# A graph network in six edge sweeps: four of them taken over two halves of the edge list at once, with a rebuilt softmax and a message pass on three queues

## The chip, the cores and the metric

The kernel runs on one core of a Trainium2 chip. The metric is device time in microseconds (us), median of the runs.

## The reference, cut to what matters

Four layers run one after another over the same 103,125 edges, sorted by destination, and 3,125 nodes of 64 features. Each gathers a row of a node table for every edge and reduces over the edges of one destination.

```python
edge_index = jnp.stack([src, dst])
h = jnp.maximum(_layernorm(x, axis=-1), 0.0)
x = x + _L0_gnn_ref(h, edge_index, ...)      # twice: x + segment_sum(x[src], dst), then a matrix
h = jnp.maximum(_layernorm(x, axis=-1), 0.0)
x = x + _L1_gnn_ref(h, ..., edge_index, edge_type_4)   # twice: msg = H[etype, src] * norm[seg]; segment_sum
h = jnp.maximum(_layernorm(x, axis=-1), 0.0)
x = x + _L2_gnn_ref(h, edge_index, edge_type_8, ...)   # four score columns per edge, softmax over each
                                                       # destination, mean of the four, sum of weighted messages
h = jnp.maximum(_layernorm(x, axis=-1), 0.0)
x = x + _L3_gnn_ref(h, ..., edge_index)                # maximum over each destination's edges
return x
```

## The kernel before

The edge list is padded and cut into 202 blocks of 512 edges. A sweep goes through all blocks: GpSimd gathers 128 rows with one indirect DMA, four of them per block, TensorE turns the block to features x edges, VectorE runs a segmented scan along the edges (a flag of 0 starts a new run), TensorE turns the result back, ScalarE copies it out and stores it in `scan_d`. After a sweep GpSimd gathers from `scan_d` the row in which each node's run ends, and a node stage makes the next table. There are six sweeps: two for the first layer, two for the second (their rows are scaled by a per-edge norm), one for the attention scores, one for the maximum. Between the score sweep and the last one stand a softmax over pieces of the edge list on 104 partitions, and a message pass that loads the stored messages, two blocks at once (block b and block b + 101) on 128 partitions. A ring of 12 blocks lies between GpSimd and its readers. Each of these parts is a program block of its own, and the next starts when every engine has ended the one before.

Of the kernel before, what the change touches and what calls it, by code (L numbers as in the profile page):

```python
# [30 lines left out]
D = 64  # L31
NP = 125
# [24 lines left out]
HALF = NBP // 2  # L57
EPS = 1e-5
# [15 lines left out]
def build(nc, A, out):  # L74
    with ExitStack() as ctx:
# [6 lines left out]
        def sem(name):  # L82
# [32 lines left out]
        hn = sb("hn", [NP, NK, D])  # L115
        rn = sb("rn", [NP, NK, D])
        gn128 = sb("gn", [128, NK, D])
        gn = gn128[0:NP]
        small = sb("small", [128, 8, 32])
        straddle = sb("straddle", [NP, NK])  # L120
        fold = sb("fold", [PQ, PCS])
        srow = sb("srow", [1, 3, PQ + 1])
# [7 lines left out]
        G2 = G[:, :, :, :].rearrange("p r c w -> p (r c w)")[:, 0:4 * CPB * 2 * D].rearrange(  # L130
            "p (s h c f) -> p s h c f", s=4, c=CPB, h=2)
# [92 lines left out]
        kinds_up = sem("kinds_up"); folded = sem("folded"); fold_out = sem("fold_out"); edge_major = sem("edge_major")  # L224
        FC = PL // 512
        TB = BPP * CPB // 2

        def fold_pe(pe, src, rowt, n):

            pe.wait_ge(kinds_up, n)  # L230
            for j in range(FC):
                if j >= 2:
                    pe.wait_ge(fold_out, (n - 1) * FC + j - 1)
                pe.matmul(ps[2 + j % 2][0:PCS, :], fold[:, :], src[:, 512 * j:512 * (j + 1)], start=True, stop=True
                          ).then_inc(folded, 1)
            pe.wait_ge(fold_out, n * FC)
# [6 lines left out]
        def fold_act(a, rowt, n, scale=1.0):  # L243
            for j in range(FC):
                a.wait_ge(folded, (n - 1) * FC + j + 1)
                a.activation(rowt[:, 512 * j:512 * (j + 1)], ps[2 + j % 2][0:PCS, :], ACT.Copy, scale=scale).then_inc(fold_out, 1)
# [13 lines left out]
        t8s = PA[:, 2 * HEADS:3 * HEADS].bitcast(I32)  # L260
        heads_i = PA[0:NP, 3 * HEADS:4 * HEADS].bitcast(I32)
# [13 lines left out]
        def load_types(sp):  # L275
            for dst, src in ((em3(srcs), em(A["src_it"])), (em3(t4s), em(A["t4_it"])), (em3(t8s), em(A["t8_it"])),
                             (heads_i, row_bcast(A["dst_heads"], NP, HEADS))):
                sp.dma_start(dst, src).then_inc(types_in, 16)
# [31 lines left out]
        def count_rows(v):  # L310

            L = dve_line
            v.wait_ge(types_in, 64)
            for t in (t4s, t8s):
                L.step(v, v.tensor_scalar(PB[:, 0:HEADS], t, float(N), None, ALU.mult))
                L.step(v, v.tensor_tensor(t, PB[:, 0:HEADS], srcs, ALU.add))
# [105 lines left out]
        def norms(v):  # L422
# [7 lines left out]
            "scalar": {t: zero_fill(t) for t in range(1, TURNS)} | {  # L430
                14: lambda a: (zero_fill(14)(a), fold_act(a, PA[0:PCS, 0:PL], 1))},
            "gpsimd": {1: node_numbers, 4: gather_rows},
            "tensor": {10: lambda pe: carry_pe(pe, 1, False), 12: lambda pe: carry_pe(pe, 2, True),
                       14: lambda pe: fold_pe(pe, pc, PA[0:PCS, 0:PL], 1)},
# [45 lines left out]
        def ends_gathered(v, j):  # L480
            v.wait_ge(end_rows[j], at(end_rows[j], 16 * GROUPS[j][1]))

# [87 lines left out]
        flag_in = [sem(f"flag_in{j}") for j in range(FLAGS)]  # L570
        gathered = [sem(f"gathered{j}") for j in range(RING)]
# [3 lines left out]
        messages_in = [sem(f"messages_in{j}") for j in range(4)]  # L575
# [11 lines left out]
        sent.update({s.num: 0 for s in (*idx_in, *flag_in, *gathered, *spread_in, *stored, *msg_out, *messages_in, *progress)})  # L587

        def through(s, i, off):

            return i * BODY + (sent[s.num] + off)

        def landed(s, i, u, n, by=16):

            return i * (BODY // n * by) + (sent[s.num] + (u // n + 1) * by)
# [13 lines left out]
        def all_blocks(eng, body, side=None):  # L609


            side = side or {}
            for u in range(BODY):
                body(0, u, BODY)
            cuts = sorted({1, TURNS, *side})
            for lo, hi in zip(cuts, cuts[1:]):
                if lo in side:
                    side[lo](eng)
                with eng.Fori(lo, hi) as i:
                    for u in range(BODY):  # L620
                        body(i, u, BODY)
            for u in range(TAIL):
                body(TURNS, u, TAIL - 1 - u)
# [10 lines left out]
        def sweep(kind, table, idx_dram, scale=False, side={}):  # L634
# [12 lines left out]
            with nc.Block() as block:  # L647
                @block.sync
                def _(sp):
# [16 lines left out]
                    all_blocks(sp, body, side.get("sync"))  # L666
                    for j, s in enumerate(stored):
                        sp.wait_ge(s, sent[s.num] + 16 * len(range(j, NBP, 4)))
# [212 lines left out]
        def sweep_messages():  # L881


            hold2 = hold_d[0:NBP * BLK].rearrange("(h b e) -> b h e", h=2, e=BLK)
            msg2, scan2 = (d[0:NBP * BLK, :].rearrange("(h b p c) f -> b p h c f", h=2, p=128, c=CPB) for d in (msg_d, scan_d))
            with nc.Block() as block:  # L886
                @block.sync
                def _(sp):
                    def body(i, u, left):
                        b = i * BODY + u  # L890
                        gated(sp, scanned, through(scanned, i, u + 1 - FLAGS))
                        sp.dma_start(hold[:, u % FLAGS, :], hold2[b].unsqueeze(1).to_broadcast([2, D, BLK])
                                     ).then_inc(flag_in[u % FLAGS], 16)
                        gated(sp, scaled, through(scaled, i, u - 3))
                        sp.dma_start(G2[:, u % 4], msg2[b]).then_inc(messages_in[u % 4], 16)
                    pair_blocks(sp, body)
# [4 lines left out]
                def _(pe):  # L901
# [17 lines left out]
                    pair_blocks(pe, body)  # L919

                @block.vector
                def _(v):
# [3 lines left out]
                    def scale_rows(i, u):  # L926
                        s = messages_in[u % 4]
                        wait_for(v, s, landed(s, i, u, 4))
                        wait_for(v, turned_, through(turned_, i, u - 1))
                        for h in range(2):  # L930
                            ins = v.tensor_tensor(GS2[:, u % 2, :, h, :], G2[:, u % 4, h, :, :],  # L931
# [4 lines left out]
                    def body(i, u, left):  # L936
# [3 lines left out]
                        s = flag_in[u % FLAGS]  # L940
# [6 lines left out]
                    pair_blocks(v, body)  # L947

                @block.scalar
                def _(a):  # L950
# [8 lines left out]
                    pair_blocks(a, body)  # L959
# [3 lines left out]
            for ring in (flag_in, messages_in, stored):  # L963
                for j, s in enumerate(ring):
                    sent[s.num] += 16 * len(range(j, HALF, len(ring)))

        def pair_blocks(eng, body):

            for u in range(BODY):
                body(0, u, BODY)  # L970
            with eng.Fori(1, HALF // BODY) as i:
                for u in range(BODY):
                    body(i, u, BODY)
            for u in range(HALF % BODY):
                body(HALF // BODY, u, HALF % BODY - 1 - u)
# [20 lines left out]
        with nc.Block() as block:  # L996
            @block.sync
            def _(sp):
# [4 lines left out]
                first_indices(sp, A["src_it"])  # L1003
# [35 lines left out]
            def _(v):  # L1039
# [22 lines left out]

                L.step(v, v.memset(w4[0:D, :], 1.0))
# [9 lines left out]
        sweep("sum", tab_d, A["src_it"], side=first_side)  # L1073
# [6 lines left out]
        with nc.Block() as block:  # L1080
# [5 lines left out]
            def _(v):  # L1086
                L = dve_line
                for j in ALL:
# [55 lines left out]
            def _(sp):  # L1144
                first_indices(sp, A["src_it"])
                sp.wait_ge(zfill, n_zfill)
                for c, ks in enumerate(backs):
# [4 lines left out]
                 (tab_out, 16 * len(backs)))  # L1152
# [46 lines left out]
        sweep("sum", tab_d, A["src_it"], side={  # L1199
# [11 lines left out]
        with nc.Block() as block:  # L1211
# [5 lines left out]
            def _(v):  # L1217
                L = dve_line
                L.step(v, v.tensor_tensor(xn[:, :, :], xn[:, :, :], rows[:, 0, :].unsqueeze(1).to_broadcast([NP, NK, D]), ALU.add))

# [55 lines left out]
            def _(sp):  # L1276
                first_indices(sp, idx4_d)
                store_tables4(sp)
        add_sent(*all_ends, (turn_in, len(GROUPS)), (turn_pe, 2 * QUADS), (turn_act, 2 * QUADS),
                 (mm_pe, NK), (mm_act, NK), (tab_out, 16 * len(GROUPS)), (sqrt_req, len(GROUPS)), (sqrt_done, len(GROUPS)))  # L1280

        sweep("sum", tab4_d, idx4_d, scale=True)


        with nc.Block() as block:
# [5 lines left out]
            def _(v):  # L1291
                L = dve_line
                add_to_roots(v, 1)
                for j in ALL:
# [20 lines left out]
            def _(sp):  # L1315
                first_indices(sp, idx4_d)
                store_tables4(sp)
        add_sent(*all_ends, (turn_in, len(GROUPS)), (turn_pe, QUADS), (turn_act, QUADS),
                 (mm_pe, NK), (mm_act, NK), (tab_out, 16 * len(GROUPS)))

        sweep("sum", tab4_d, idx4_d, scale=True)
# [20 lines left out]
        with nc.Block() as block:  # L1342
# [6 lines left out]
            def _(v):  # L1349
# [13 lines left out]
                add_to_roots(v, 2)  # L1363
                for j in ALL:
# [7 lines left out]
                    v.sem_inc(turn_in, 1)  # L1372
                spread_and_copy(ALL[-1])
# [39 lines left out]
            def _(sp):  # L1413
                first_indices(sp, idx8_d)
# [6 lines left out]
                for s in range(4):  # L1421
# [3 lines left out]
                 (spread_out, 16 * NK), (sqrt_req, len(GROUPS)), (sqrt_done, len(GROUPS)))  # L1425

        capp = PC[0:PQ, 0:PL // 2].bitcast(BF16)

        def piece_caps(v):

            L = dve_line
            L.step(v, v.tensor_scalar(pb, same_prev[:, :], 0.5, 2.0, ALU.subtract, ALU.mult))
            L.step(v, v.tensor_scalar(capp, pb, BIG, None, ALU.mult))
            L.step(v, v.tensor_scalar(small[0:PQ, 7, 0:1], small[0:PQ, 6, 3:4], BIG, None, ALU.mult))

        sweep("score", tab8_d, idx8_d, side={"vector": {1: piece_caps}})


        s_in = sem("s_in"); exp_req = sem("exp_req"); exp_done = sem("exp_done")
# [192 lines left out]
```

## Time and profile before

| | |
|---|---|
| median of the runs | 7324.41 us (7317.14 to 7324.8) |
| the profiled execution's own time | 7328.07 us |
| its span | 7326.3 us |
| POOL (GpSimd) busy | 4867.5 us, 66% |
| PE (TensorE) busy | 3536.2 us, 48% |
| DVE (VectorE) busy | 2807.7 us, 38% |
| ACT (ScalarE) busy | 788.5 us, 11% |

The page also cuts the span into 40 equal slices of 183 us, with the busy share in tenths and TensorE's granted clock in tenths of full speed:

```profile
PE   2233243333334333334333334777774354799997
POOL 5777776777775777776777773777773001777776
PEclk9999975555555555555555555555555555555555
```

The six stretches of sevens in the POOL row are the six sweeps. The dips between them are the node stages, and the stretch of zeros is the softmax and the message pass. Time between instructions in which the engine waited for nothing that the profile shows is put down as "issue".

### The profile page before, as it was taken

Reading aid. Unit: us, or ns where it says so; the run is one execution under the profiler, and the core shown is the slowest. Engines: PE = TensorE matmul, PEld = TensorE weight load, DVE = VectorE, ACT = ScalarE, POOL = GpSimd, SP = SyncE. Lnnn points to the kernel's source line nnn. Section 1 sums busy time; section 2 is a strip of 40 time slices with the busy share of each in tenths; the row PEclk is TensorE's granted clock in tenths of the full one; section 3 lists DMA queues with packets and bytes.
Section 4 is the critical chain, followed back from the end, with each engine's and each line's share of the span. In section 5 each row is a group of like instructions: output and inputs, shape, how many; then the busy total and the mean of one; then the engine's idle time right before and its main releaser. Section 6 shows DMA issues by size and latency. Waiting matters only on the chain. (4 is left out here: it accounts for less than half of the span.)

```text
span 7326.3 us, 71622 instructions
## 1 busy us (share of the span) xinstructions
PE 3536.2 (48%) x12764; PEld 1841.2 (25%) x12764; DVE 2807.7 (38%) x3210; ACT 788.5 (11%) x1748; POOL 4867.5 (66%) x5081
## 2 busy tenths in 40 slices
PE   2233243333334333334333334777774354799997
PEld 1111122222222222222222222222221233333332
DVE  3324422222222333332333332444445545566665
ACT  0000011000001000001000001111110011122221
POOL 5777776777775777776777773777773001777776
PEclk9999975555555555555555555555555555555555
DMA  4443332222222222222222223444442254344443
GB/s 107 92 127 94 94 94 51 66 66 66 66 65 56 66 66 66 66 66 63 66 66 66 66 66 94 126 128 128 128 127 74 85 159 126 95 110 110 110 111 88
DMA packets 781749, 653.53 MB, mean 89 GB/s; under 512 B 324944, under 2 KB 691691, under 8 KB 777553
## 3 DMA queue, kind: packets, MB, share of 16 engines
q0 software_dynamic: 163568, 194.15, 13.7%
q1 hardware_dynamic: 332533, 237.12, 11.9%
q10 hardware_dynamic: 285556, 221.26, 9.2%
q8 instruction: 30, 0.49, 0.0%
q14 instruction: 62, 0.51, 0.0%
HBM read 405.14 MB, written 246.81 MB: 89 GB/s over the span
## 5 line engine op out<-in xcount | busy, mean ns | idle before, releaser
L684 POOL DMA_INDIRECT G<-tab_d,idx x4848 | 4636.7, 956 | 1669.8 <-issue 1513.1
L708 PE MATMUL ps<-ident,G 128*64 128x128 f32 (+1 forms) x3232 | 838.5, 415 | 1760.2 <-issue 1131.2
L794 DVE TENSOR_TENSOR_SCAN run<-hold,run,ps 64x512 f32<-64x512 bf16 x808 | 1025.4, 1269 | 1505.7 <-PE ps L708 1490.6
L708 PE MATMUL ps<-ident,GS 128*64 128x128 f32 x1616 | 417.3, 413 | 1285.1 <-DVE GS L772 1285.1
L708 PEld LDWEIGHTS ps<-ident,G 128*64 128x64 f32 (+1 forms) x3232 | 445.9, 162 | 2303.4 <-issue 2246.3
L835 ACT ACTIVATE O<-ps 128x256 f32<-128x256 f32 x1010 | 386.9, 383 | 4539.9 <-PE ps L715 4525.2
L715 PE MATMUL ps<-ident,run 64*128 64x64 f32 x4040 | 742.3, 336 | 100.0 <-DVE run L794 72.3
L772 DVE TENSOR_TENSOR GS<-G,scal 128x256 f32<-128x256 f32 x404 | 172.3, 426 | 1420.4 <-DMA G<-tab_d,idx 1420.4
L715 PEld LDWEIGHTS ps<-ident,run 64*128 64x128 f32 x4040 | 566.3, 214 | 505.7 <-issue 503.6
L477 POOL DMA_INDIRECT gn<-scan_d,end_idx x150 | 149.9, 999 | 691.6 <-POOLq L886 594.9
L708 PEld LDWEIGHTS ps<-ident,GS 128*64 128x64 f32 x1616 | 216.1, 158 | 1380.4 <-issue 1350.8
L759 DVE TENSOR_TENSOR_SCAN held<-hold,held,ps 76x512 f32<-76x512 bf16 (+1 forms) x404 | 509.5, 1261 | 41.3 <-PE ps L696 27.9
L781 DVE TENSOR_TENSOR prod<-ps,held 76x512 f32<-76x512 f32 (+1 forms) x404 | 276.7, 685 | 631.8 <-PE ps L708 608.1
L696 PE MATMUL ps<-ident,EX 128*76 128x128 f32 (+1 forms) x1616 | 428.3, 420 | 47.2 <-DMA EX<-spread_d 47.2
L732 PE MATMUL ps<-act_sb,w3bt 64*64 64x512 f32 x404 | 396.5, 1083 | 0.0
L725 PE MATMUL ps<-prod,w 76*4 76x512 f32 x404 | 374.9, 1030 | 24.3 <-DVE prod L781 5.2
L794 DVE TENSOR_TENSOR_SCAN run<-cap,run,ps 64x512 f32<-64x512 bf16 x202 | 256.9, 1272 | 329.4 <-PE ps L732 329.4
L696 PEld LDWEIGHTS ps<-ident,EX 128*76 128x76 f32 (+1 forms) x1616 | 259.0, 173 | 407.2 <-issue 322.2
L847 ACT ACTIVATE O<-ps 4x512 f32<-4x512 f32 x202 | 118.4, 586 | 921.2 <-PE ps L725 921.2
L906 PE MATMUL ps<-ident,GS 128*128 128x128 f32 x404 | 109.7, 427 | 184.6 <-DVE GS L931 184.6
L931 DVE TENSOR_TENSOR GS<-G,scal 128x256 f32<-128x256 f32 x202 | 76.8, 422 | 222.2 <-DMA G<-msg_d 222.2
L830 ACT ACTIVATE act_sb<-prod 64x512 f32<-64x512 f32 x202 | 127.1, 629 | 185.4 <-ACT O L835 90.3
(223 smaller groups left out, 1516.8 us busy)
## 6 DMA issues: line engine op xcount, KB each, us to landing
scan_d<-O ACTq DMA_DIRECT2D x1010, 128.0 KB
G<-tab_d,idx POOLq DMA_INDIRECT x4848
hold<-hold_d SPq DMA_DIRECT2D x1010, 64.0 KB
EX<-spread_d SPq DMA_DIRECT2D x404, 152.0 KB
spread_d<-PC ACTq DMA_DIRECT2D x28, 1152.0 KB
msg_d<-G ACTq DMA_DIRECT2D x202, 128.0 KB, 2.3
G<-msg_d SPq DMA_DIRECT2D x101, 256.0 KB, 9.7
scan_d<-O ACTq DMA_DIRECT2D x101, 256.0 KB
```

The lines of the kernel that those rows point to most:

```text
L477: g.indirect_dma_start(gn128[:, k, :], None, scan_d[:, :], bass.IndirectOffsetOnAxis(ap=end_idx[:, k:k + 1], axis=0)).then_inc(end_rows[j] ...
L684: g.indirect_dma_start(G[:, u, c, 0:width], None, table, bass.IndirectOffsetOnAxis(ap=idx[:, u // GRP, q:q + 1], axis=0)).then_inc(gathere ...
L696: last = pe.transpose(ps[2 + u % 2][0:W, c:BLK:CPB], EX[:, u % 3, c, 0:W], ident[:, :])
L708: last = pe.transpose(ps[u % 2][0:W, c:BLK:CPB], src[:, c, cc], ident[:, :])
L715: last = pe.transpose(ps[6 + u % 2][:, c * D:(c + 1) * D], run[0:D, u % 2, c:BLK:CPB], ident[0:D, 0:D])
L725: pe.matmul(ps[4 + u % 2][0:4, :], w4[:, :], prod[:, u % 2, :], start=True, stop=True).then_inc(mixed, 1)
L732: pe.matmul(ps[4 + u % 2][0:D, :], w3bt[:, :], act_sb[:, u % 2, :], start=True, stop=True).then_inc(mixed, 1)
L759: v.tensor_tensor_scan(held[0:W, u % 2, :], hold[0:W, u % FLAGS, :], ps[2 + u % 2][0:W, :], held[0:W, (u + 1) % 2, BLK - 1:BLK], ALU.mult, ...
L772: v.tensor_tensor(GS[:, u % 2, :, 0:D], G[:, u % RING, :, 0:D], bcast(per_edge(i, u), D), ALU.mult).then_inc(scaled, 1)
L781: v.tensor_tensor(prod[0:W, u % 2, :], ps[u % 2][0:W, :], held[0:W, u % 2, :], op).then_inc(joined, 1)
L794: v.tensor_tensor_scan(run[0:D, u % 2, :], flag, val, run[0:D, (u + 1) % 2, BLK - 1:BLK], *ops).then_inc(scanned, 1)
L835: a.activation(O[:, u % 4, 0, :, :], ps[6 + u % 2][:, 0:CPB * D].rearrange("p (c f) -> p c f", c=CPB), ACT.Copy).then_inc(copied, 1)
```

## The change

The first four sweeps go through `sweep_pairs`: one step takes block b and block b + 101, so that 128 partitions instead of 64 hold features, with the same 128-row gathers, eight to a step. The scan starts anew at block 101, so the last row of the first half is loaded afterwards (`seam`) and added to the nodes whose run lies across the seam. The first of these sweeps has a ring of 6 pairs, the other three of 12. The softmax scans each piece once forward and once backward, joins the pieces through small rows, takes ln, subtracts and exponentiates in place of reciprocal and product, loads most scores while the score sweep still runs, and gets its edge-major form from one set of matmuls. The message pass loads messages on SyncE's queue in a ring of 12 (before: 4), with the first five loaded during the softmax, and the run flags on GpSimd's queue; stores stay on ScalarE's.

```diff
+AHEAD = HALF % BODY
+PAIR = 2 * CPB * D
...
+        def edge_major_pe(pe, src, w, ready):
             for j in range(2 * TB):
+                if j in ready:
+                    pe.wait_ge(kinds_up, ready[j])
                 b, c = divmod(j, CPB)
-                last = pe.transpose(ps[4 + j // TB][:, (j % TB) * PCS:(j % TB + 1) * PCS],
-                                    rowt[:, 512 * b + c:512 * (b + 1):CPB], ident[0:PCS, 0:PCS])
+                last = pe.matmul(ps[4 + j // TB][:, (j % TB) * PCS:(j % TB + 1) * PCS], src[:, 512 * b + c:512 * (b + 1):CPB],
+                                 w[:, :], start=True, stop=True)
...
+        seam_in = sem("seam_in")
+        def load_seam(sp):
+            sp.dma_start(seam[:, :], row_bcast(scan_d[HALF * BLK - 1, :], NP, D)).then_inc(seam_in, 16)
+        def seam_rows(v):
+            v.wait_ge(seam_in, at(seam_in, 16))
+            dve_line.step(v, v.tensor_tensor(seam_part, seam[:, :].unsqueeze(1).to_broadcast([NP, NK, D]),
+                                             bcast(straddle[:, :], D), ALU.mult))
+        def ends_gathered(v, j, seamed=True):
             v.wait_ge(end_rows[j], at(end_rows[j], 16 * GROUPS[j][1]))
+            if seamed:
+                dve_line.step(v, v.tensor_tensor(gn[:, slots(j), :], gn[:, slots(j), :], seam_part[:, slots(j), :], ALU.add))
...
+        def load_messages(sp, i, u):
+            gated(sp, scaled, through(scaled, i, u + 1 - BODY))
+            sp.dma_start(G2[:, u % BODY], msg2[i * BODY + u]).then_inc(messages_in[u % BODY], 16)
+        def sweep_pairs(table, idx_dram, per, scale=False, side={}):
...
+                @block.gpsimd
+                def _(g):
+                    def body(i, u, left):
+                        if u % 2 == 0:
+                            s = idx_in[u // 2 % 3]
+                            gated(g, s, landed(s, i, u, 6, 16, per))
+                        freed = scaled if scale else turned_
+                        gated(g, freed, through(freed, i, u + 1 - per, per))
+                        for c in range(CPB):
+                            for h in range(2):
+                                q = (u % 2 * 2 + h) * CPB + c
+                                g.indirect_dma_start(GP[:, u, c, h, :], None, table,
+                                                     bass.IndirectOffsetOnAxis(ap=idx[:, u // 2 % 3, q:q + 1], axis=0)
+                                                     ).then_inc(gathered[u], 16)
+                    all_blocks(g, body, side.get("gpsimd"), HALF, per)
...
+                @block.tensor
+                def _(pe):
+                    def turn(i, u):
+                        if scale:
+                            wait_for(pe, scaled, through(scaled, i, u + 1, per))
+                        else:
+                            s = gathered[u % per]
+                            wait_for(pe, s, landed(s, i, u, per, full, per))
+                        gated(pe, scanned, through(scanned, i, u - 1, per))
+                        src = GS2[:, u % 2] if scale else GP[:, u % per]
+                        for c in range(CPB):
+                            last = pe.transpose(ps[u % 2][:, c:BLK:CPB], src[:, c, :, :].rearrange("p h f -> p (h f)"), ident[:, :])
+                        last.then_inc(turned_, 1)
+                    def body(i, u, left):
+                        if left:
+                            turn(i, u + 1)
+                        wait_for(pe, scanned, through(scanned, i, u + 1, per))
+                        gated(pe, copied, through(copied, i, u - 1, per))
+                        for c in range(CPB):
+                            last = pe.transpose(ps[6 + u % 2][:, c * 128:(c + 1) * 128], run[:, u % 2, c:BLK:CPB], ident[:, :])
+                        last.then_inc(backt, 1)
+                    turn(0, 0)
+                    all_blocks(pe, body, side.get("tensor"), HALF, per)
+                @block.vector
+                def _(v):
+                    dve_line.step(v, v.memset(run[:, :, :], 0.0))
+                    def scale_rows(i, u):
+                        s = gathered[u % per]
+                        wait_for(v, s, landed(s, i, u, per, full, per))
+                        wait_for(v, turned_, through(turned_, i, u - 1, per))
+                        for h in range(2):
+                            ins = v.tensor_tensor(GS2[:, u % 2, :, h, :], GP[:, u % per, :, h, :],
+                                                  bcast(scal[:, bass.ds(i * (per * CPB) + (u + h * HALF) * CPB, CPB)], D), ALU.mult)
+                        ins.then_inc(scaled, 1)
+                    def body(i, u, left):
+                        if scale and left:
+                            scale_rows(i, u + 1)
+                        wait_for(v, turned_, through(turned_, i, u + 1, per))
+                        s = flag_in[u % FLAGS]
+                        wait_for(v, s, landed(s, i, u, FLAGS, 16, per))
+                        wait_for(v, scanned, through(scanned, i, u, per))
+                        wait_for(v, backt, through(backt, i, u - 1, per))
+                        v.tensor_tensor_scan(run[:, u % 2, :], hold[:, u % FLAGS, :], ps[u % 2][:, :],
+                                             run[:, (u + 1) % 2, BLK - 1:BLK], ALU.mult, ALU.add).then_inc(scanned, 1)
+                    if scale:
+                        scale_rows(0, 0)
+                    all_blocks(v, body, side.get("vector"), HALF, per)
+                @block.scalar
+                def _(a):
+                    def body(i, u, left):
+                        wait_for(a, backt, through(backt, i, u + 1, per))
+                        wait_for(a, stored[u % 3], landed(stored[u % 3], i, u - 3, 3, 16, per))
+                        a.activation(O[:, u % 3], ps[6 + u % 2][:, :].rearrange("p (c h f) -> p h c f", h=2, f=D), ACT.Copy
+                                     ).then_inc(copied, 1)
+                        gated(a, copied, through(copied, i, u + 1, per))
+                        a.dma_start(scan2[i * per + u], O[:, u % 3]).then_inc(stored[u % 3], 16)
+                    all_blocks(a, body, side.get("scalar"), HALF, per)
...
+        def sweep_messages():
+            with nc.Block() as block:
+                @block.gpsimd
+                def _(g):
+                    def body(i, u, left):
+                        gated(g, scanned, through(scanned, i, u + 1 - FLAGS))
+                        g.dma_start(hold[:, u % FLAGS, :], hold2[i * BODY + u].unsqueeze(1).to_broadcast([2, D, BLK])
+                                    ).then_inc(hold_in[u % FLAGS], 16)
+                    all_blocks(g, body, count=HALF)
+                @block.sync
+                def _(sp):
+                    def body(i, u, left):
+                        if left >= AHEAD:
+                            load_messages(sp, i, u + AHEAD)
+                    all_blocks(sp, body, count=HALF)
...
-        sweep("sum", tab_d, A["src_it"], side=first_side)
+        sweep_pairs(tab_d, A["src_pair"], BODY // 2, side=first_side)
...
-        sweep("sum", tab4_d, idx4_d, scale=True)
+                 (mm_pe, NK), (mm_act, NK), (tab_out, 16 * len(GROUPS)), (sqrt_req, len(GROUPS)), (sqrt_done, len(GROUPS)),
+                 (seam_in, 16))
+        sweep_pairs(tab4_d, idx4_d, BODY, scale=True)
...
+        def load_scores(n):
+            def load(sp):
+                (_, p0), (turn, p1) = parts[n - 1:n + 1]
+                if turn:
+                    for j, s in enumerate(stored):
+                        sp.wait_ge(s, sent[s.num] + 16 * (p1 * BPP // 4))
+                for r in range(4):
+                    sp.dma_start(PA[r * PCS + p0:r * PCS + p1, 0:PL], score_d[r].rearrange("(i f) -> i f", i=PCS)[p0:p1, :]
+                                 ).then_inc(s_in, 16)
+            return load
+        sweep("score", tab8_d, idx8_d, side={
+            "vector": {1: piece_caps, 3: lead_mask, 5: trail_mask, 7: piece_flag_rows},
+            "tensor": {4: piece_flags_pe}, "sync": {7: load_scores(1), 12: load_scores(2)},
+            "sync_end": load_scores(3)})
...
+                load_scores(4)(sp)
+                for u in range(AHEAD):
+                    load_messages(sp, 0, u)
             @block.vector
             def _(v):
                 L = dve_line
-                v.wait_ge(s_in, 64)
-                scan_pieces(v, b_, capp, small[0:PQ, 7, 0:1], a_, ALU.min, ALU.max, -BIG, False)
-                L.step(v, v.tensor_tensor(b_, b_, last_of_run[:, :], ALU.mult))
-                scan_pieces(v, c_, same_next, small[0:PQ, 6, 1:2], b_, ALU.mult, ALU.add, 0.0, True)
-                L.step(v, v.tensor_tensor(a_, a_, c_, ALU.subtract))
-                v.sem_inc(exp_req, 1)
-                v.wait_ge(exp_done, 1)
-                scan_pieces(v, b_, same_prev, small[0:PQ, 6, 0:1], a_, ALU.mult, ALU.add, 0.0, False)
-                L.step(v, v.tensor_tensor(b_, b_, last_of_run[:, :], ALU.mult))
-                scan_pieces(v, c_, same_next, small[0:PQ, 6, 1:2], b_, ALU.mult, ALU.add, 0.0, True)
-                L.step(v, v.reciprocal(b_, c_))
-                L.step(v, v.tensor_tensor(a_, a_, b_, ALU.mult))
-                v.sem_inc(kinds_up, 1)
+                back = slice(None, None, -1)
+                def across(n, t, rows_, rest, op0, op1):
+                    L.step(v, v.tensor_copy(scol[:, 0:2], t[:, 0:PL:PL - 1]))
+                    v.sem_inc(heads_at, 1)
+                    L.step(v, v.memset(from_left[:, 0:1], rest))
+                    L.step(v, v.memset(from_right[:, PQ:PQ + 1], rest))
+                    v.wait_ge(heads_up, n)
+                    L.step(v, v.tensor_copy(piece_rows[:, 4 * PQ:6 * PQ], ps[6][0:1, 0:2 * PQ]))
+                    v.tensor_tensor_scan(from_left[:, 1:PQ + 1], rows_[0], tail_row, rest, op0, op1)
+                    L.step(v, v.tensor_tensor_scan(from_right[:, 0:PQ][:, back], rows_[1][:, back], head_row[:, back],
+                                                   rest, op0, op1))
+                    v.sem_inc(sides_at, 1)
+                    v.wait_ge(sides_up, n)
+                    L.step(v, v.tensor_copy(scol[:, 2:4], ps[7][0:PQ, 0:2]))
+                v.wait_ge(s_in, 64 * (len(parts) - 1))
+                L.step(v, v.tensor_tensor_scan(c_, cap_prev, a_, -BIG, ALU.min, ALU.max))
+                L.step(v, v.tensor_tensor_scan(c_[:, back], cap_next[:, back], c_[:, back], -BIG, ALU.min, ALU.max))
+                across(1, c_, cap_rows, -BIG, ALU.min, ALU.max)
+                L.step(v, v.scalar_tensor_tensor(c_, cap_lead, scol[:, 2:3], c_, ALU.min, ALU.max))
+                v.wait_ge(trail_up, 2)
+                L.step(v, v.scalar_tensor_tensor(c_, cap_trail, scol[:, 3:4], c_, ALU.min, ALU.max))
+                for j in range(CH):
+                    L.step(v, v.tensor_tensor(chunk(a_, j), chunk(a_, j), chunk(c_, j), ALU.subtract))
+                    v.sem_inc(exp_req, 1)
+                v.wait_ge(exp_done, CH)
+                L.step(v, v.tensor_tensor_scan(c_, same_prev[:, :], b_, 0.0, ALU.mult, ALU.add))
+                L.step(v, v.tensor_tensor(c_, c_, last_of_run[:, :], ALU.mult))
+                L.step(v, v.tensor_tensor_scan(b_[:, back], same_next[:, back], c_[:, back], 0.0, ALU.mult, ALU.add))
+                across(2, b_, all_rows, 0.0, ALU.mult, ALU.add)
+                L.step(v, v.scalar_tensor_tensor(b_, lead, scol[:, 2:3], b_, ALU.mult, ALU.add))
+                for j in range(CH):
+                    L.step(v, v.scalar_tensor_tensor(chunk(b_, j), chunk(trail, j), scol[:, 3:4], chunk(b_, j), ALU.mult, ALU.add))
+                    v.sem_inc(ln_req, 1)
+                for j in range(CH):
+                    v.wait_ge(ln_done, j + 1)
+                    L.step(v, v.tensor_tensor(chunk(a_, j), chunk(a_, j), chunk(b_, j), ALU.subtract))
+                    v.sem_inc(exp_req, 1)
                 edge_major_out(v, scal[:, :], 2)
...
+                edge_major_pe(pe, a_, mean_fold, {2 * TB // CH * j: 2 + j for j in range(CH)})
             @block.scalar
             def _(a):
-                a.wait_ge(exp_req, 1)
-                a.activation(a_, a_, ACT.Exp).then_inc(exp_done, 1)
-                fold_act(a, attrow, 2, 0.25)
+                a.wait_ge(trail_up, 1)
+                a.activation(cap_trail, trail, ACT.Copy, bias=-CAP / 2, scale=CAP).then_inc(trail_up, 1)
+                for j in range(CH):
+                    a.wait_ge(exp_req, j + 1)
+                    a.activation(chunk(b_, j), chunk(a_, j), ACT.Exp).then_inc(exp_done, 1)
+                for j in range(CH):
+                    a.wait_ge(ln_req, j + 1)
+                    a.activation(chunk(b_, j), chunk(b_, j), ACT.Ln).then_inc(ln_done, 1)
+                for j in range(CH):
+                    a.wait_ge(exp_req, CH + j + 1)
+                    a.activation(chunk(a_, j), chunk(a_, j), ACT.Exp).then_inc(kinds_up, 1)
```

## Rows read from the trace of the kernel before

**Rows 1.** Waits of POOL, whole run; total us, times, longest us.

```profile
POOL G L684 <- issue: 1513.1, 4820, 43.5
POOL gn L477 <- POOLq L886: 594.9, 1, 594.9
```

**Rows 2.** Groups by line, 5330 to 6100 us; busy us, mean ns | idle before, releasers.

```profile
L684 POOL DMA_INDIRECT G<-tab_d,idx x209 | 197.2, 944 | 63.7 <-issue 63.4 <-DMA idx<-idx_d 0.3
...
L906 PE MATMUL ps<-ident,GS 128*128 128x128 f32 x328 | 89.1, 427 | 151.7 <-DVE GS L931 151.7
L916 PE MATMUL ps<-ident,run 128*128 128x128 f32 x320 | 88.3, 430 | 14.6 <-DVE run L944 12.9
...
L931 DVE TENSOR_TENSOR GS<-G,scal 128x256 f32<-128x256 f32 x164 | 62.4, 421 | 181.3 <-DMA G<-msg_d 181.3
...
L1463 DVE RECIPROCAL PB<-PC 104x4096 f32<-104x4096 f32 x1 | 25.8, 25753 | 0.0
L212 DVE TENSOR_TENSOR_SCAN PC<-same_next,scol,PB 104x4096 f32<-104x4096 bf16 x2 | 17.5, 8752 | 0.1
```

**Rows 3.** Waits of SyncE's queue, whole run: the softmax block.

```profile
SPq L1440 <- PEq L1440: 157.4, 1, 157.4
```

More of the change, by code:

```diff
@@ L114, in build @@
         xn = sb("xn", [NP, NK, D])
[L115 to L118, printed above, removed]
+        node_tiles = sb("node_tiles", [128, 3, NK, D])
+        hn, rn, gn = (node_tiles[0:NP, j] for j in range(3))
+        gn128 = node_tiles[:, 2]
         small = sb("small", [128, 8, 32])
@@ L312, in count_rows @@
             L = dve_line
-            v.wait_ge(types_in, 64)
-            for t in (t4s, t8s):
+            v.wait_ge(types_in, 80)
+            for t, of in ((t4s, pair_srcs), (t8s, srcs)):
                 L.step(v, v.tensor_scalar(PB[:, 0:HEADS], t, float(N), None, ALU.mult))
-                L.step(v, v.tensor_tensor(t, PB[:, 0:HEADS], srcs, ALU.add))
+                L.step(v, v.tensor_tensor(t, PB[:, 0:HEADS], of, ALU.add))
             v.sem_inc(idx_up, 1)
@@ L570, in build @@
         flag_in = [sem(f"flag_in{j}") for j in range(FLAGS)]
+        hold_in = [sem(f"hold_in{j}") for j in range(FLAGS)]
         gathered = [sem(f"gathered{j}") for j in range(RING)]
@@ L574, in build @@
         msg_out = [sem(f"msg_out{j}") for j in range(RING)]
-        messages_in = [sem(f"messages_in{j}") for j in range(4)]
+        messages_in = [sem(f"messages_in{j}") for j in range(BODY)]
         turned_ = sem("turned_blocks")
@@ L586, in build, with through, landed @@
         progress = (turned_, scaled, scanned, heldt, held_up, joined, relued, mixed, backt, copied)
[L587 to L595, printed above, removed]
+        sent.update({s.num: 0 for s in (*idx_in, *flag_in, *hold_in, *gathered, *spread_in, *stored, *msg_out, *messages_in, *progress)})
+        def through(s, i, off, per=BODY):
+            return i * per + (sent[s.num] + off)
+        def landed(s, i, u, n, by=16, per=BODY):
+            return i * (per // n * by) + (sent[s.num] + (u // n + 1) * by)
         def wait_for(eng, s, value):
@@ L607, in gated, with all_blocks @@
                 eng.sem_inc(armed, 1)
-        def all_blocks(eng, body, side=None):
+        def all_blocks(eng, body, side=None, count=NBP, per=BODY):
             side = side or {}
-            for u in range(BODY):
-                body(0, u, BODY)
-            cuts = sorted({1, TURNS, *side})
+            turns, tail = divmod(count, per)
+            for u in range(per):
+                body(0, u, per)
+            cuts = sorted({1, turns, *side})
             for lo, hi in zip(cuts, cuts[1:]):
@@ L619, in all_blocks @@
                 with eng.Fori(lo, hi) as i:
[L620 to L623, printed above, removed]
+                    for u in range(per):
+                        body(i, u, per)
+            for u in range(tail):
+                body(turns, u, tail - 1 - u)
         def first(i, u):
@@ L896, in _ @@
-                    pair_blocks(sp, body)
+                        if u % 2 == 0 and not (isinstance(i, int) and i == 0 and u < 6):
+                            s = gathered[(u - 5) % per]
+                            gated(sp, s, landed(s, i, u - 5, per, full, per))
+                            j = u // 2 % 3
+                            sp.dma_start(idx[:, j, :], idx_dram[i * (per // 2) + u // 2]).then_inc(idx_in[j], 16)
+                        gated(sp, scanned, through(scanned, i, u + 1 - FLAGS, per))
@@ new lines, in body @@
+                        sp.dma_start(hold[:, u % FLAGS, :], hold2[i * per + u].unsqueeze(1).to_broadcast([2, D, BLK])
+                                     ).then_inc(flag_in[u % FLAGS], 16)
+                    all_blocks(sp, body, side.get("sync"), HALF, per)
+                    for j, s in enumerate(stored[0:3]):
+                        sp.wait_ge(s, sent[s.num] + 16 * len(range(j, HALF, 3)))
+                @block.gpsimd
[13 more added lines that the diff above has]
+                    all_blocks(g, body, side.get("gpsimd"), HALF, per)
@@ new lines, in sweep_pairs @@
+            for s, on in ((turned_, True), (scaled, scale), (scanned, True), (backt, True), (copied, True)):
+                sent[s.num] += HALF * on
+            for ring, n, by in ((idx_in, -(-HALF // 2), 16), (flag_in, HALF, 16), (gathered[0:per], HALF, full),
+                                (stored[0:3], HALF, 16)):
+                for j, s in enumerate(ring):
+                    sent[s.num] += by * len(range(j, n, len(ring)))
+        def sweep_messages():
[13 more added lines that the diff above has]
+                    all_blocks(sp, body, count=HALF)
@@ L958, in body @@
                         a.dma_start(scan2[b], O[:, u % 4]).then_inc(stored[u % 4], 16)
-                    pair_blocks(a, body)
+                    all_blocks(a, body, count=HALF)
             for s in (turned_, scaled, scanned, backt, copied):
                 sent[s.num] += HALF
-            for ring in (flag_in, messages_in, stored):
+            for ring in (hold_in, messages_in, stored):
                 for j, s in enumerate(ring):
                     sent[s.num] += 16 * len(range(j, HALF, len(ring)))
[L967 to L975, printed above, removed]
         def blk(d):
@@ L1087, in _ @@
                 L = dve_line
+                seam_rows(v)
                 for j in ALL:
@@ L1372, in _ @@
                     v.sem_inc(turn_in, 1)
+                L.step(v, v.memset(G[:, :, :, 2 * D + R8:], 1.0))
                 spread_and_copy(ALL[-1])
@@ L1436, in build @@
-        sweep("score", tab8_d, idx8_d, side={"vector": {1: piece_caps}})
-        s_in = sem("s_in"); exp_req = sem("exp_req"); exp_done = sem("exp_done")
+            L.step(v, v.tensor_scalar(cap_prev, same_prev[:, :], 0.5, CAP, ALU.subtract, ALU.mult))
+            L.step(v, v.tensor_scalar(cap_next, same_next[:, :], 0.5, CAP, ALU.subtract, ALU.mult))
+            L.step(v, v.tensor_scalar(small[0:PQ, 7, 0:2], small[0:PQ, 6, 0:2], 0.5, CAP, ALU.subtract, ALU.mult))
+            L.step(v, v.memset(last_of_run[:, PL - 1:PL], 1.0))
@@ new lines, in piece_caps, with lead_mask, trail_mask @@
+            v.sem_inc(cols_at, 1)
+        def lead_mask(v):
+            L = dve_line
+            L.step(v, v.tensor_tensor_scan(lead, same_prev[:, :], same_prev[:, :], 1.0, ALU.mult, ALU.mult))
+            L.step(v, v.tensor_scalar(cap_lead, lead, 0.5, CAP, ALU.subtract, ALU.mult))
+        def trail_mask(v):
+            back = slice(None, None, -1)
+            dve_line.step(v, v.tensor_tensor_scan(trail[:, back], same_next[:, back], same_next[:, back], 1.0,
+                                                  ALU.mult, ALU.mult))
+            v.sem_inc(trail_up, 1)
@@ new lines, in piece_flags_pe, with piece_flag_rows @@
+        def piece_flags_pe(pe):
+            pe.wait_ge(cols_at, 1)
+            for j, col in enumerate((all_prev, all_next, small[0:PQ, 7, 0:1], small[0:PQ, 7, 1:2])):
+                last = pe.matmul(ps[6][0:1, j * PQ:(j + 1) * PQ], col, ident[0:PQ, 0:PQ], start=True, stop=True)
+            last.then_inc(rows_up, 1)
+        def piece_flag_rows(v):
+            v.wait_ge(rows_up, 1)
+            dve_line.step(v, v.tensor_copy(piece_rows[:, 0:4 * PQ], ps[6][0:1, 0:4 * PQ]))
+        def load_scores(n):
[8 more added lines that the diff above has]
+            return load
@@ L1509, in _ @@
                     if j == 0:
-                        v.wait_ge(seam_in, 16)
-                    L.step(v, v.tensor_tensor(o, over(seam, j), bcast(straddle[:, sl], D), ALU.mult))
+                        v.wait_ge(seam_in, at(seam_in, 16))
+                    L.step(v, v.tensor_tensor(o, over(seam[:, :], j), bcast(straddle[:, sl], D), ALU.mult))
                     L.step(v, v.tensor_tensor(o, o, over(rows[:, 3, :], j), ALU.add))
-                    ends_gathered(v, j)
+                    ends_gathered(v, j, False)
                     L.step(v, v.tensor_tensor(g, g, o, ALU.add))
```

140 lines of the change are left out of this document (80 added, 60 removed).

## The prediction

> In the first four sweeps the end is set by GpSimd. An indirect gather takes 944 ns [rows 2] and about 0.31 us of issue stands before each [rows 1], so 808 gathers need some 1010 us in every sweep. The change keeps all 808. It halves the scans and transposes on VectorE and TensorE, but these wait for the gathers, so that halving is worth almost nothing. Each of the four node stages after them gains a seam load, a product and one more addition per group on VectorE; I put this and the longer last store at 3 us a stage, 12 us lost.
>
> The gain lies where GpSimd stands still, 594.9 us between the score sweep and the gathering of the message sums [rows 1]. The softmax block holds 157.4 us of it [rows 3]. Of eight long scans of 8.7 us four go, minus 35 us; the reciprocal of 25.8 us goes [rows 2]. Three more full-length VectorE passes, each about half a scan, cost 13 us. Earlier score loads and the single set of matmuls should give back about 20 us. Sum: about 65 us.
>
> The rest, about 425 us without the score sweep's tail, is the message pass: 4.2 us for each of 101 steps. There VectorE waits for message loads, 181.3 us in 82 steps [rows 2]. With 12 loads ahead and the flags on another queue this wait should go, and TensorE becomes the limit: eight transposes of 427 to 430 ns make 3.43 us a step [rows 2], 350 us in all. That saves 75 us, with the five loads made early.
>
> 7324 - 65 - 75 + 12 gives about 7196 us.
>
> The strongest way to a slower kernel is that eight-gather steps and pair stores leave GpSimd waiting in the first four sweeps: a tenth of a microsecond more for each of their 3232 gathers costs 323 us and ends near 7520 us.
>
> I predict 7196 us, range 7140 to 7255. Faster by over 0.2%: 0.90; within 0.2%: 0.04; slower: 0.06.

## The result and the profile after

The changed kernel takes 7072.86 us (median of four runs, 7070.7 to 7076.34) against 7324.6 us before: ratio 0.9659, 95% interval 0.9642 to 0.9675, or 252 us less. The forecast was 7196 us, 7140 to 7255.

Three rows of the page after, over 40 equal slices (177 us each), answer to the three shown ahead of the prediction:

```profile
PE   1111122122113222222222222577777454899996
...
POOL 5777876777775677777677777477777424777776
PEclk9999999999999555555555555555555576555555
```

The sevens of POOL are still there in all six sweeps. The stretch where GpSimd stood still has shrunk, and in it TensorE's granted clock leaves 0.5 for the first time since the second sweep.

Waits of POOL over the whole run answer to [rows 1]; columns as there:

```profile
POOL G L939 <- issue: 1027.4, 3226, 43.6
POOL G L697 <- issue: 490.2, 1608, 0.3
POOL hold L1022 <- DVE run L1079: 119.3, 86, 6.7
POOL hold L1022 <- POOLq L1636: 111.1, 1, 111.1
...
POOL node_tiles L473 <- POOLq L1017: 14.2, 1, 14.2
```

The gathers' issue time is the same to 5 us in 1513. The 594.9 us between the score sweep's last gather and the gathering of the message sums are now 342.6 us by POOL's start times: 111.1 us until its first flag load, 217.3 us of flag loads, 14.2 us until the gathers. The softmax block's row in the waits of SyncE's queue answers to [rows 3]:

```profile
SPq L1636 <- PEq L1636: 94.6, 1, 94.6
```

Groups by line in the message pass, 5700 to 5930 us, answer to [rows 2]:

```profile
L1079 DVE TENSOR_TENSOR_SCAN run<-hold,run,ps 128x512 f32<-128x512 bf16 x101 | 128.8, 1275 | 36.6 <-PE ps L1041 25.2 <-DMA hold<-hold_d 10.1 <-PE ps L1051 0.6
L1051 PE MATMUL ps<-ident,run 128*128 128x128 f32 x404 | 85.6, 346 | 81.9 <-ACT O L1090 55.8 <-DVE run L1079 22.8 <-issue 2.8
...
L1041 PE MATMUL ps<-ident,GS 128*128 128x128 f32 x404 | 77.6, 327 | 4.3 <-DVE GS L1066 4.3
L1066 DVE TENSOR_TENSOR GS<-G,scal 128x256 f32<-128x256 f32 x202 | 74.1, 408 | 0.0
```

VectorE no longer waits for messages at all. It is busy 187 of the 216 us between the first and the last scan (a product and a scan overlap a little, so the busy times of the two lines add up to more), and the step from scan to scan has a median of 1.85 us and a mean of 2.16 us (before: 4.12 and 4.09 us).

Where the 254 us between the two profiled spans come from, by the start times of each stage's first gather (for the softmax, of its score loads; for the message pass, the end of the softmax block and the first gather of its sums):

| stage, with the node stage after it | before, us | after, us | difference |
|---|---|---|---|
| first sweep | 1188.1 | 1167.6 | -20.5 |
| second, third and fourth sweep | 3344.3 | 3348.1 | +3.8 |
| score sweep | 1022.0 | 1038.9 | +16.9 |
| softmax block | 159.1 | 99.2 | -59.9 |
| message pass | 427.1 | 232.2 | -194.9 |
| its sums, maximum sweep, end | 1141.0 | 1141.2 | +0.2 |

What comes before the first gather took 0.4 us more. So the four sweeps named first in the change give 17 us, the softmax 60 us, and the message pass 195 us, while the score sweep lost 17 us. The message pass was the part that the experiments took apart. How one message load is issued on SyncE's queue, from the view of that line (duration in ns, minimum, median, maximum), first the kernel before, then after:

```profile
L895 SPq DMA_DIRECT2D G<-msg_d x101: 467/2807/3862, 5759.2 to 6165.9; - x101
```

```profile
L900 SPq DMA_DIRECT2D G<-msg_d x101: 367/373/1483, 5600.9 to 5898.2; - x101
```

A load of the same 256 KB holds SyncE's queue for 2.81 us (median) while the flags share it, and for 0.37 us once they are gone. With 0.55 us for the flag load and the gaps between, 2.81 us nearly fills the old step of 4.1 us.

### The profile page after: what moved, and what is told of

The parts are those of the page before. It is cut to its first block and busy times, and to the rows that moved or that the text cites. A ratio compares the mean times of both kernels' runs of the same rounds, so it can differ in the third digit from the quotient of the medians.

```text
span 7072.3 us, 56107 instructions
## 1 busy us (share of the span) xinstructions
PE 2891.5 (41%) x9564; PEld 1551.9 (22%) x9564; DVE 2275.7 (32%) x2830; ACT 725.9 (10%) x1342; POOL 4962.5 (70%) x5182
## 5 line engine op out<-in xcount | busy, mean ns | idle before, releaser
L990 DVE TENSOR_TENSOR_SCAN run<-hold,run,ps 128x512 f32<-128x512 bf16 x404 | 515.6, 1276 | 1717.0 <-PE ps L955 1714.6
L955 PE MATMUL ps<-ident,G 128*128 128x128 f32 x808 | 219.8, 428 | 1744.9 <-DMA G<-tab_d,idx 1744.9
L1001 ACT ACTIVATE O<-ps 128x512 f32<-128x512 f32 x404 | 241.2, 597 | 3952.9 <-PE ps L964 3944.7
L721 PE MATMUL ps<-ident,G 128*76 128x128 f32 (+1 forms) x1616 | 420.1, 415 | 331.6 <-DMA G<-tab_d,idx 258.8
L955 PEld LDWEIGHTS ps<-ident,G 128*128 128x128 f32 x808 | 145.0, 217 | 1817.6 <-issue 1719.8
L955 PEld LDWEIGHTS ps<-ident,GS 128*128 128x128 f32 x808 | 144.5, 217 | 1663.9 <-issue 1599.4
L964 PE MATMUL ps<-ident,run 128*128 128x128 f32 x1616 | 437.4, 426 | 35.3 <-DVE run L990 15.3
L721 PEld LDWEIGHTS ps<-ident,G 128*76 128x76 f32 (+1 forms) x1616 | 227.6, 165 | 783.1 <-issue 757.2
L964 PEld LDWEIGHTS ps<-ident,run 128*128 128x128 f32 x1616 | 322.9, 224 | 111.7 <-issue 110.0
L473 POOL DMA_INDIRECT node_tiles<-scan_d,end_idx x150 | 153.4, 1022 | 112.6 <-issue 43.9
```

The source lines that it names most:

```text
L721: last = pe.transpose(ps[u % 2][0:W, c:BLK:CPB], src[:, c, cc], ident[:, :])
L955: last = pe.transpose(ps[u % 2][:, c:BLK:CPB], src[:, c, :, :].rearrange("p h f -> p (h f)"), ident[:, :])
L964: last = pe.transpose(ps[6 + u % 2][:, c * 128:(c + 1) * 128], run[:, u % 2, c:BLK:CPB], ident[:, :])
L990: v.tensor_tensor_scan(run[:, u % 2, :], hold[:, u % FLAGS, :], ps[u % 2][:, :], run[:, (u + 1) % 2, BLK - 1:BLK], ALU.mult, ALU.add).then ...
```

## Experiments

Theory Q: SyncE's queue, which took a flag load and a message load in every step, set the old step. Rival L: the ring of 4 message slots was too shallow. Two further questions: whether TensorE's higher clock made the pass fast, and whether the pairs of the sweeps matter for it.

**Flags back on SyncE's queue.** The GpSimd block of the message pass is gone, and SyncE issues

```diff
                     def body(i, u, left):
+                        gated(sp, scanned, through(scanned, i, u + 1 - FLAGS))
+                        sp.dma_start(hold[:, u % FLAGS, :], hold2[i * BODY + u].unsqueeze(1).to_broadcast([2, D, BLK])
+                                     ).then_inc(hold_in[u % FLAGS], 16)
                         if left >= AHEAD:
                             load_messages(sp, i, u + AHEAD)
```

> The changed kernel with one thing undone: in the message pass the run flags go back to SyncE's queue, ahead of each message load; the ring of 12 and the five early loads stay. Theory Q (SyncE's queue was the limit: one message load held it for a median of 2.81 us and one flag load for 0.55 us while both were on it, 0.37 us for a load once the flags had left): the step goes back to 4.0 to 4.2 us, the message pass to about 415 us, the kernel to about 7255 us. Rival L (the ring of 4 was too shallow, the queue did not matter): the step stays near 2.3 us and the kernel at 7070 to 7095 us.

Measured: 7283.91 us, 211 us above the changed kernel, ratio to before 0.9939 (0.9923 to 0.9956). That is 29 us above what theory Q gave: the step is 4.21 us in the mean, and the message pass takes 433 us where 415 were expected (427 in the kernel before). SyncE's queue in the timeline (start, duration in us), message loads and flag loads in turn:

```profile
5879.89 3.35 SPq L900 DMA_DIRECT2D G<-msg_d  x1
5883.60 0.55 SPq L1022 DMA_DIRECT2D hold<-hold_d  x1
5884.54 2.85 SPq L900 DMA_DIRECT2D G<-msg_d  x1
5887.74 0.56 SPq L1022 DMA_DIRECT2D hold<-hold_d  x1
```

In these rows the queue is never free for longer than 0.4 us. With 12 slots the messages are early, so VectorE now waits for the flags behind them; its waits from 5720 to 6130 us:

```profile
DVE run L1074 <- DMA hold<-hold_d: 197.3, 85, 3.2
```

Theory Q holds in its mechanism: with the queue undone and the deep ring kept, the gain of the message pass is gone.

**Message ring of 4.** Ring of 4 slots and four early loads, flags still on GpSimd's queue:

```diff
-AHEAD = HALF % BODY
+AHEAD = 4
+MSG = 4
...
-            gated(sp, scaled, through(scaled, i, u + 1 - BODY))
-            sp.dma_start(G2[:, u % BODY], msg2[i * BODY + u]).then_inc(messages_in[u % BODY], 16)
+            gated(sp, scaled, through(scaled, i, u + 1 - MSG))
+            sp.dma_start(G2[:, u % MSG], msg2[i * BODY + u]).then_inc(messages_in[u % MSG], 16)
```

> The changed kernel with the message ring back at 4 slots (and so four early loads); flags stay on GpSimd's queue. Theory Q: a load lands a median of 7.7 us after its issue, and four steps of 2.2 us make 8.8 us, so the ring just suffices: step 2.2 to 2.6 us, kernel 7070 to 7115 us. Rival L: the wait for messages comes back, step about 4.2 us, kernel about 7260 us.

Measured: 7072.36 us (7069.23 to 7073.39), the time of the changed kernel; mean step 2.13 us. The wait for messages is small:

```profile
L1067 DVE TENSOR_TENSOR GS<-G,scal 128x256 f32<-128x256 f32 x202 | 75.4, 415 | 21.8 <-DMA G<-msg_d 20.5
```

Rival L falls: the 12 slots bought nothing once the flags were elsewhere.

**Flags on ScalarE's queue.** Is it SyncE's queue, or any queue that has both?

```diff
                 def _(a):
+                    def load_flags(i, u):
+                        gated(a, scanned, through(scanned, i, u + 1 - FLAGS))
+                        a.dma_start(hold[:, u % FLAGS, :], hold2[i * BODY + u].unsqueeze(1).to_broadcast([2, D, BLK])
+                                    ).then_inc(hold_in[u % FLAGS], 16)
```

with five flag loads ahead of the pass and one, five steps ahead, in every step; GpSimd has none.

> The changed kernel with the run flags of the message pass on ScalarE's queue, beside the stores, in place of GpSimd's; the loads keep SyncE's queue for themselves. With the flags on SyncE's queue that queue moved 384 KB a step in 4.15 us, and a load held it for 2.99 us. If any one queue that carries 256 KB and the flags in each step is held up in this way (theory P), ScalarE's queue now is: its step goes to 4.1 us or more, the message pass to 415 us, the kernel to about 7285 us. If it was only the loads that could not bear the flags ahead of them (rival S), the step stays at 2.2 to 2.4 us and the kernel at 7070 to 7095 us.

Measured: 7286.72 us (7283.91 to 7289.26), as with the flags on SyncE; mean step 4.22 us. Now the stores are the ones that are held up, in the timeline of ACT (0.38 us each in the changed kernel):

```profile
5904.78 2.40 ACTq L1094 DMA_DIRECT2D scan_d<-O  x1
5907.42 0.55 ACTq L1080 DMA_DIRECT2D hold<-hold_d  x1
```

Theory P holds and rival S falls: either hardware queue (SyncE's or ScalarE's), given 256 KB and the flags in each step, needs 4.2 us for it, 93 GB/s on that queue (384 KB in 4.22 us).

**Every transpose of the message pass twice.** `for c in range(2 * CPB): c %= CPB` in both transpose loops of the pass.

> The changed kernel with every transpose of the message pass issued twice, sixteen a step in place of eight; the second writes the same values. If a transpose occupies TensorE for its share of the busy time (eight take 1.35 us at a granted clock of 1.0 and 2.16 us at 0.5), sixteen need 2.7 us a step at the high clock and 4.3 us at the low one: message pass 275 to 440 us, kernel 7115 to 7285 us, nearer the low end if the clock stays up. Rival, the prediction's price: a transpose costs its mean duration, 327 to 346 ns here, in series; then sixteen need 5.4 us a step, message pass 545 us, kernel about 7385 us.

Measured: 7080.27 us (7071.15 to 7084.87), mean step 2.14 us. Both theories put it too high. The groups from 5700 to 5940 us:

```profile
L1053 PE MATMUL ps<-ident,run 128*128 128x128 f32 x808 | 120.5, 293 | 22.0 <-ACT O L1092 15.8 <-DVE run L1081 5.0 <-issue 1.0
L1042 PE MATMUL ps<-ident,GS 128*128 128x128 f32 x808 | 108.3, 279 | 4.3 <-DVE GS L1068 4.3
```

The two lines overlap each other too: between the first and the last scan TensorE is busy 196 of 214 us with 1616 transposes, 0.12 us each, though the mean duration of one reads 279 to 293 ns. In a row they overlap. From 5740 to 5900 us the granted clock was 0.99 (its level of 2.4 GHz). Twice the transposes fit into a step as long as the changed kernel's 2.16 us, so at that clock TensorE is not its limit.

**The first four sweeps block by block.** Each `sweep_pairs(...)` is a `sweep("sum", ...)` again, in the old order of indices; no seam.

> The changed kernel with the first four sweeps taken block by block as before (no seam, no pairs); softmax and message pass as changed. Theory: the four sweeps end with the gathers either way, so only the stalls of the first sweep come back (21 us between the two traces): kernel 7085 to 7095 us, message pass unchanged near 231 us. Rival: TensorE's higher granted clock in the message pass hangs on the lighter transposes of the sweeps ahead of it; then the message pass runs at the clock of 0.5 and slows to 3.4 us a step by the prediction's price, kernel 7190 us or more.

Measured: 7089.79 us (7084.35 to 7094.32), 17 us more than the changed kernel, mean message step 2.17 us. The pairs give these 17 us: in the trace of this run the first sweep with its node stage takes 1187.4 us again (1188.1 before, 1167.6 changed), and the next three keep their time to 1 us. The message pass does not depend on the pairs; its granted clock was 0.74 to 0.84 in stretches of 20 us from 5740 to 5900 us, so the rival falls.

**Half of the stores.** `a.dma_start(scan2[b][:, 0], O[:, u % 4, 0])` in place of both halves; the sums of the second half of the edge list are left out.

> The changed kernel in which the message pass stores only the first of the two halves of its running sums, so the sums of the second half of the edge list are left out: 128 KB a step in place of 256 KB. If the slow steps of the changed kernel, in which ScalarE waits for a store before it can copy (134 us in all), are what lifts the step from VectorE's 1.85 us to the mean of 2.2 us, the message pass falls from about 225 us to 190 us and the kernel to 7035 to 7045 us. If TensorE's changes of clock do it, the step stays and the kernel is at 7065 to 7075 us.

Measured: 7069.19 us (7064.27 to 7072.24), mean step 2.04 us; ScalarE still waited 113.1 us for stores (133.7 us in the changed kernel). Neither side was met well: the pass is some 12 us shorter in the trace (219 us), not 35, and the bytes of the stores explain little more than a third of what lies between 1.85 and 2.16 us. The busy share of the DMA engines in the changed kernel's pass reads 1.11 at 300 GB/s (5740 to 5900 us), with half the stores still 1.13 at 253 GB/s. What holds the stores stays open.

## Why the prediction was right and wrong

The direction was right, and the change gained nearly twice what was forecast, 252 us in place of 128. The step that failed is the limit of the message pass and its price: TensorE was to become the limit, as "eight transposes of 427 to 430 ns make 3.43 us a step, 350 us in all". That took the mean duration of a transpose for the time it occupies TensorE. Transposes in a row overlap. The trace of the kernel before had the right number in its busy times: in the message pass 328 transposes of scaled messages keep TensorE busy for 89.1 us and 320 transposes of running sums for 88.3 us, 0.27 us each at a granted clock of 0.5 (its level of 1.2 GHz), so eight need at most 2.19 us and the pass 221 us. It measured 232 us, with a mean step of 2.16 us.

With 221 us in the sum the forecast would have been 7067 us, but that it comes so near is in part luck, as TensorE does not set the step. VectorE does: its product (messages times edge weights) and its scan need 1.85 us together, the median step, and it is busy 187 of the 216 us between the first and the last scan. The mean step is longer by the late steps in between: VectorE waits 25 us in all for TensorE, TensorE 56 us for ScalarE's copies, and ScalarE 134 us for its stores. With half the bytes stored the mean step was 2.04 us; what else holds the stores is open.

The price is wrong at either level of TensorE's clock. At the start of the pass the granted clock was 0.50 (5710 to 5716 us), TensorE worked without a gap, and then the clock rose to 1.00, the level of 2.4 GHz (5718 to 5726 us). From the timeline of the changed kernel (start, duration in us; four transposes a row):

```profile
5711.60 1.06 PE L1041 MATMUL ps<-ident,GS 128*128 128x128 f32 x4
5712.58 1.13 PE L1051 MATMUL ps<-ident,run 128*128 128x128 f32 x4
5713.50 1.06 PE L1041 MATMUL ps<-ident,GS 128*128 128x128 f32 x4
5714.51 1.10 PE L1051 MATMUL ps<-ident,run 128*128 128x128 f32 x4
5715.40 0.93 PE L1041 MATMUL ps<-ident,GS 128*128 128x128 f32 x4
...
5718.89 0.72 PE L1051 MATMUL ps<-ident,run 128*128 128x128 f32 x4 [0.56 <-DVE run L1079]
5719.54 0.62 PE L1041 MATMUL ps<-ident,GS 128*128 128x128 f32 x4
5720.73 0.72 PE L1051 MATMUL ps<-ident,run 128*128 128x128 f32 x4 [0.57 <-DVE run L1079]
```

At 0.50 eight transposes follow every 1.9 us, and VectorE's steps there took 1.90, 1.85 and 2.53 us, the last with 0.61 us of waiting for TensorE. At 1.00 TensorE stands idle for 0.56 us in each step and the step is 1.85 us. So at the lower level TensorE would have been about level with VectorE, by this estimate some 190 us for 101 steps before any wait, and far from 350. From 5740 to 5900 us the granted clock was 0.84 in the mean, while in the kernel before it stayed at 0.50 through the pass. No run without the flags in the way held it at 0.50 through a whole pass, so how much of the gain the higher level gives is not shown.

The main cause of the measured gain is the run flags' move off the queue that carries a 256 KB transfer in every step. In the kernel before, SyncE's queue issued a flag load and a message load in every step of 4.1 us, and the message load held it for 2.81 us. With the flags alone put back on SyncE's queue the kernel took 7283.9 us, 211 us more than changed; on ScalarE's queue, beside the stores, 7286.7 us. The prediction had the wait for messages and its end right, but gave it to the deep ring and the queue together: with the ring back at 4 slots and the flags left on GpSimd the kernel took 7072.4 us, as fast as with 12, and with the flags put back the ring of 12 did not help. The ring is not a cause.

The Trainium skill, DMA: Bandwidth & Descriptors, "Issuing engines are not separate DMA queues", says that starting DMAs on several engines only saves the time a sequencer needs to start them, usually small beside the DMA itself. Here that time was not small: 2.81 us a load with flags on the queue, 0.37 us without, in a step of 4.1 us.

The softmax was right in its sum, 65 us forecast and 59.9 us measured (159.1 to 99.2 us), but not in every term. Four long scans and the reciprocal of 25.75 us are gone and three more full-length passes of 4.4 to 5.6 us came (16.5 us, where 13 were put down). The 20 us put down for earlier score loads and the single set of matmuls came to 6.4 us: the wait for scores fell from 16.1 to 11.4 us, and the wait for the last matmuls from 14.95 to 13.26 us. Smaller steps between the scans gave back part of the rest.

The price of the gathers was right: they keep 0.94 us and 0.31 us of issue, and the second to fourth sweeps with their node stages grew by 3.8 us together, where 9 us were forecast. Two terms were missing, of opposite sign. The halving of TensorE's work was put at almost nothing, but in the first sweep of the kernel before GpSimd had stood still for 13.6 us at 511 us into the run, and for 4.2 us earlier, until TensorE freed a ring slot; that sweep and its node stage lost 20.5 us where 3 us more were forecast, and with block-by-block sweeps put back the kernel took 17 us more. And the score sweep grew by 16.9 us, by work that the new softmax put beside it (last section).

The way to a slower kernel, dearer gathers, did not come: the mean of one in the first four sweeps is 961 ns before and after.

## What to carry to other kernels

Where a group of short matmuls runs back to back, price it by busy time over count, not by the mean duration of one: here 0.27 us against 0.43 us, which is 129 us over the pass, about the size of the whole error. Then look which engine comes next: here VectorE at 1.85 us a step. When an engine waits for loads, look at how long the issuing queue is held by each of them before adding buffers; here a transfer that took 2.8 us to issue on a shared queue and 0.37 us alone needed another queue, not more slots. Work moved beside a stage that GpSimd bounds has to be looked at for what it does to GpSimd.

## What the runs showed of the hardware

Flag loads of 128 KB, in which two runs of 1 KB are read by 64 partitions each, slow SyncE's and ScalarE's queues more than their bytes say. With 256 KB a step alone SyncE's queue kept a mean step of 2.16 us, 122 GB/s, without being the limit; with the flags it needed 4.21 us for 384 KB, 93 GB/s. GpSimd's queue took the same flag loads in 0.79 us of its time each. The traces show where the queue's time goes. There are stretches in which only the queue with the flags moves data, and in them the busy share of the 16 DMA engines is 0.13 to 0.14, about that of two of them, at 44 to 46 GB/s. The first two rows are from the run with the flags on SyncE's queue, the third from the one with the flags on ScalarE's (stretch; its length, busy times of the engines, granted clock, DMA share, GB/s).

```profile
5882.70:5883.60 0.90, 0.70 (x4) 0.73 (x5) 0.61 (x2) 0.00 (x0) 0.00 (x0) 0.50 0.13 44
5886.90:5887.90 1.00, 0.77 (x4) 0.80 (x5) 0.64 (x2) 0.00 (x0) 0.00 (x0) 0.50 0.13 45
5906.70:5907.60 0.90, 0.00 (x0) 0.00 (x0) 0.90 (x3) 0.00 (x0) 0.00 (x0) 0.50 0.14 46
```

At 45 GB/s a flag load would take 2.9 us (an estimate), most of a step of 4.2 us. That these packets are the flags' is inferred from the stretches moving with them from queue to queue. Whether the way the load is written (its outermost count is 2), the common source of its reads or the queue's depth does it was not tried.

A gather on GpSimd can stand still for the whole of a long VectorE operation. In the score sweep of the changed kernel (timeline; start, duration in us) one gather took 10.10 us in place of 0.94 while VectorE built a mask:

```profile
4747.22 10.10 POOL L697 DMA_INDIRECT G<-tab_d,idx  x1 [0.30 <-issue]
4747.28 8.66 DVE L1599 TENSOR_TENSOR_SCAN node_tiles<-same_prev 104x4096 bf16<-104x4096 bf16 x1
4755.98 1.23 DVE L1600 TENSOR_SCALAR PC<-node_tiles 104x4096 bf16<-104x4096 bf16 x1
```

A second took 9.46 us beside the other mask scan of 8.66 us. Together they account for 17.7 us; in the kernel before, two stretched gathers beside its mask work in that sweep lost 4.9 us. The difference is 12.8 of the 16.9 us by which the stage grew; another 2.5 us lie between the last gather and the score loads (8.7 to 11.2 us). The sweep's own scans, which take one input from PSUM, leave the gathers at 0.94 us. The Trainium skill, SBUF — State Buffer, "Who interferes with whom", says that a VectorE instruction with two SBUF inputs contends with GpSimd instructions that read SBUF, that the shared port pair is an exclusive lock, and that the order of issue decides who blocks. The trace agrees that the gather does not end before the scan: it ended 1.38 and 0.76 us after the two scans. By its records, though, the gather began 0.06 and 0.04 us before them and was still the one that waited.
